# Eight-core post-layernorm block: the last token block's final normalisation computed with tokens on partitions

### What is the reference?

```python
def _layernorm(x, axis=-1, eps=1e-5):
    m = jnp.mean(x, axis=axis, keepdims=True)
    v = jnp.var(x, axis=axis, keepdims=True)
    return (x - m) / jnp.sqrt(v + eps)

scale = jnp.mean(jnp.abs(weight))                       # 2048 x 2048
w_t = jnp.clip(jnp.round(weight / (scale + EPS)), -1.0, 1.0)
ffn = einsum('bsi,oi->bso', x, w_t * scale) + bias

x = _layernorm(x + attn(x))      # attn: r,k,v,o and ck,cr,cv products, two inner layernorms
x = _layernorm(x + ffn(x))       # the fourth normalisation; x is 4 x 2048 x 2048 fp32
```

### What does the change do?

The last block's fourth normalisation is made with tokens on partitions, in three tiles of 128 tokens that overlap (they begin at 0, 128 and 214). TensorE takes chunks of S, S2, of x and of its squares as the stationary operand and one column of 1/2048 as the moving one: 24 such products leave partial means and mean squares, one token to a partition. S and S2 now end with chunk 13; chunks 14 and 15 enter as they are. VectorE adds up the partial sums, and variance, 1/sqrt and shift are 128x3. TensorE transposes x in 48 fp32 pieces of 128x128, four to a PSUM bank, and ScalarE and VectorE evict the banks in turn, with scale and shift for each partition. Rows of tokens are stored in half rows, of the last tile only the rows that are new. The last group of block 1's normalisation (two VectorE operations of 128x1368) moves ahead of the add of chunk 13.

```diff
--- before.py
+++ after.py
@@ -21,6 +21,7 @@
 EARLY = 12
 ROWS = (0, 128, 215)
 FIRST = 3
+TOK = (0, 128, W - 128)
 ABS = 5
 BEGIN = ((0, 0, 1, 7, 8, 10), (0, 0, 0, 0, 1, 3), (0, 0, 0, 0, 1, 3))
 TAIL = 4
@@ -147,7 +148,8 @@
           for w in ("r", "k", "v", "o", "ck", "cr", "cv")}
     wtf = nc.dram_tensor("wt_ffn", [SL, 128, CH, 128], F32, kind="ExternalInput").ap()
     vec_d = nc.dram_tensor("vecs", [128, 12, CH], F32, kind="ExternalInput").ap()
-    outB = nc.dram_tensor("outB", [3, 128, CH, XP], F32, kind="ExternalOutput").ap()
+    outB = nc.dram_tensor("outB", [2, 128, CH, XP], F32, kind="ExternalOutput").ap()
+    outR = nc.dram_tensor("outR", [W, D], F32, kind="ExternalOutput").ap()
     x1s = nc.dram_tensor("x1s", [3, 128, CH, XP], F32, kind="Internal").ap()
     wts = nc.dram_tensor("wts", [SL // 2, 128, 2, CH, 128], FP8, kind="Internal").ap()
 
@@ -165,6 +167,7 @@
             for b in range(2)]
     X = at("X", [128, 3, 17, XP], F32, 33024)
     Xh = at("Xh", [128, 3, 17, 2 * XP], BF16, 33024)
+    yr = [at(f"yr{t}", [128, D], F32, 33024 + 8192 * t) for t in range(3)]
     x4h = [at("x4a", [128, 3, 8, XP], F32, 103200), at("x4b", [128, 3, 8, XP], F32, 0)]
     GRID = 103456
     wsl = [at(f"wsl{j}", [128, CH, 128], BF16, GRID + 4096 * j) for j in range(16)]
@@ -222,6 +225,7 @@
     gx1 = at("gx1", [128, CH], F32, o_); o_ += 64
     gx2 = at("gx2", [128, CH], F32, o_); o_ += 64
     zs = at("zs", [128, CH, 2], F32, o_); o_ += 128
+    fin = at("fin", [128, 2, 3], F32, o_); o_ += 32
     S = [at(f"S{i}", [128, 2, 344], F32, first) for i, (first, _) in enumerate(S_at)]
     S2 = [at(f"S2{i}", [128, 2, 344], F32, second) for i, (_, second) in enumerate(S_at)]
 
@@ -331,7 +335,7 @@
     Z3_AT = {(4, 0): (7, 0), (6, 0): (7, 1), (8, 0): (7, 2), (10, 0): (7, 3),
              (13, 0): (8, 0), (15, 0): (8, 1), (1, 1): (8, 2), (3, 1): (8, 3),
              (9, 1): (9, 0), (11, 1): (9, 1), (13, 1): (9, 2), (15, 1): (9, 3),
-             (7, 2): (10, 0), (9, 2): (10, 1), (11, 2): (10, 2), (13, 2): (10, 3)}
+             (6, 2): (10, 0), (8, 2): (10, 1), (10, 2): (10, 2), (12, 2): (10, 3)}
 
     def wait_f8(e, s, b):
         i = 16 * b + s
@@ -346,6 +350,16 @@
         else:
             i = TAIL * b + s - SL + TAIL
             e.wait_ge(s_ca[i % 2], 16 * (i // 2 + 1))
+
+    LASTU = U[("f8", SL - 1, 2)]
+    Y_BANK = [P_SQ] + [(LASTU + 1 + i) % 6 for i in range(6)]
+
+    def fin_col(kind, t, i):
+        j = 4 * (3 * kind + t) + i
+        return ps[P_SUM][:, j:j + 1]
+
+    def y_bank(i):
+        return ps[Y_BANK[i % 7]]
 
     CVS = [key for key in ORDER if key[0] == "cv"]
 
@@ -397,12 +411,19 @@
             tern_store(t)
             if t + 2 < 32:
                 tern_load(t + 2)
-        for b in range(3):
+        for b in range(2):
             for g in range(4):
                 e.wait_ge(s_z, z_count(8 + b) + g + 1)
                 e.dma_start(out=outB[b, :, 4 * g:4 * g + 4, :], in_=x4(b, 4 * g, 4)).then_inc(s_out[g], 16)
+        for t in range(3):
+            skip = 256 - TOK[2] if t == 2 else 0
+            for h in range(2):
+                e.wait_ge(s_za, 5 + 2 * t + h)
+                e.wait_ge(s_zd, 6 + 2 * t + h)
+                e.dma_start(out=outR[TOK[t] + skip:TOK[t] + 128, 1024 * h:1024 * h + 1024],
+                            in_=yr[t][skip:128, 1024 * h:1024 * h + 1024]).then_inc(s_out[t], 16)
         for g in range(4):
-            e.wait_ge(s_out[g], 48)
+            e.wait_ge(s_out[g], 64 if g < 3 else 32)
 
     def pool_prog(e):
         def load(i):
@@ -567,6 +588,51 @@
             e.wait_ge(s_sf, 2 * (n - 3) + 2)
             e.matmul(ps[P_SQ][:, c0:343], ones[:, :], S2[S_SET[n]][:, 0, c0:343],
                      start=True, stop=True).then_inc(s_st, 1)
+
+        def last_stats():
+            one = ones[:, 0:1]
+            e.wait_ge(s_ab, 8)
+            e.wait_ge(s_fS, FOLD[(11, 6)] + 1)
+            for t in range(3):
+                for h in range(2):
+                    e.matmul(fin_col(0, t, h), S[S_SET[11]][:, h, 1 + TOK[t]:129 + TOK[t]], one,
+                             start=True, stop=True)
+            wait_f8(e, SL - 2, 2)
+            for t in range(3):
+                e.matmul(fin_col(0, t, 2), x4c(2, SL - 2)[:, 1 + TOK[t]:129 + TOK[t]], one,
+                         start=True, stop=True)
+            e.wait_ge(s_fQ, FOLD[(11, 6)] + 1)
+            for t in range(3):
+                for h in range(2):
+                    e.matmul(fin_col(1, t, h), S2[S_SET[11]][:, h, 1 + TOK[t]:129 + TOK[t]], one,
+                             start=True, stop=True)
+            f = FOLD[(11, 7)]
+            for i in range(2):
+                if i:
+                    wait_f8(e, SL - 1, 2)
+                    for t in range(3):
+                        e.matmul(fin_col(0, t, 3), x4c(2, SL - 1)[:, 1 + TOK[t]:129 + TOK[t]], one,
+                                 start=True, stop=True)
+                e.wait_ge(s_sq, SQI[(11, 7)] + 1 + i)
+                for t in range(3):
+                    mm = e.matmul(fin_col(1, t, 2 + i), sqt[:, f % 2, i, 1 + TOK[t]:129 + TOK[t]], one,
+                                  start=True, stop=True)
+            mm.then_inc(s_st, 1)
+
+        def last_rows():
+            for i in range(12):
+                t, j = i // 4, i % 4
+                if 0 < i < 7:
+                    e.wait_ge(s_ea, EV[ORDER[LASTU - 6 + i]])
+                elif i >= 7:
+                    if (i - 7) % 2:
+                        e.wait_ge(s_zd, 6 + (i - 7) // 2)
+                    else:
+                        e.wait_ge(s_za, 5 + (i - 7) // 2)
+                for c in range(4):
+                    tr = e.transpose(y_bank(i)[:, 128 * c:128 * c + 128],
+                                     x4c(2, 4 * j + c)[:, 1 + TOK[t]:129 + TOK[t]], ident[:, :])
+                tr.then_inc(s_lift, 1)
 
         def unit_begin(w, s, b):
             key = (w, s, b)
@@ -668,7 +734,8 @@
                 ln_stats(9)
             if key == ("f8", 3, 2):
                 ln_stats(10)
-        ln_stats(11)
+        last_stats()
+        last_rows()
 
     def scalar_prog(e):
         def rsqrt1(b, t0, t1):
@@ -924,10 +991,10 @@
         for b in range(3):
             for s in range(SL):
                 evict("f8", s, b)
-                if s % 2 and s + b > 1:
+                if (s, b) == (SL - 2, 2):
+                    square5(b, s - 1)
+                elif s % 2 and s + b > 1 and (s, b) != (SL - 1, 2):
                     square5(*((b, s - 2) if s > 1 else (b - 1, SL - 1)))
-                if (s, b) == (SL - 1, 2):
-                    square5(b, s)
                 if (s, b) in MATH_AT:
                     math(MATH_AT[(s, b)])
                 if b == 0 and 5 <= s < 13:
@@ -936,7 +1003,21 @@
                 if b == 1 and 1 <= s < 9:
                     x3(2, 2 * s - 2)
                     x3(2, 2 * s - 1)
-        math(11)
+        f = FOLD[(11, 7)]
+        e.wait_ge(s_fQ, f - 1)
+        for i in range(2):
+            wait_f8(e, SL - 2 + i, 2)
+            e.activation(sqt[:, f % 2, i, 1:343], x4c(2, SL - 2 + i)[:, 1:343], AF.Square).then_inc(s_sq, 1)
+        e.wait_ge(s_var1, 3)
+        e.activation(rstd[:, 0, :], var[:, 0, :], AF.Ln, bias=_f32(EPS_LN)).then_inc(s_ln1, 1)
+        e.wait_ge(s_ln1, 6)
+        e.activation(rstd[:, 0, :], rstd[:, 0, :], AF.Exp, bias=_f32(0.0), scale=_f32(-0.5)).then_inc(s_rs1, 1)
+        e.wait_ge(s_nmr, 6)
+        for i in range(0, 12, 2):
+            t, j = i // 4, i % 4
+            e.wait_ge(s_lift, 49 + i)
+            e.activation(yr[t][:, 512 * j:512 * j + 512], y_bank(i)[:, 0:512], AF.Identity,
+                         bias=nmr[:, 0, t:t + 1], scale=rstd[:, 0, t:t + 1]).then_inc(s_za, 1)
 
     def vector_prog(e):
         def math_var(n):
@@ -1261,21 +1342,31 @@
                 if (s, b) in Z3_AT:
                     n, g = Z3_AT[(s, b)]
                     z3(n, n % 3, g)
-                if s % 2 and s >= 3:
+                if (s, b) == (SL - 2, 2):
+                    fold4(9, "f8", b, 6)
+                elif s % 2 and s >= 3 and (s, b) != (SL - 1, 2):
                     fold4(9, "f8", b, s // 2 - 1)
                 if b and s == 1:
                     fold4(9, "f8", b - 1, 7)
                     fold_end(8 + b)
-        fold4(9, "f8", 2, 7)
-        fold_end(11)
-        math(11)
-        e.wait_ge(s_sq, SQI[(11, 7)] + 1)
-        lo = lo_of("f8", 2)
-        for g in range(5):
-            if g < 4:
-                scale_rows(11, x4(2, 4 * g, 4)[:, :, 1 + lo:343], 4)
-            if g > 0:
-                shift_rows(11, z_count(10) + g - 1, x4(2, 4 * g - 4, 4)[:, :, 1 + lo:343], 4)
+        e.wait_ge(s_st, 17)
+        e.reduce_sum(fin[:, :, :], ps[P_SUM][:, 0:24].rearrange("p (a t i) -> p a t i", a=2, t=3), AX.X,
+                     apply_absolute_value=False).then_inc(s_sf, 1)
+        e.wait_ge(s_sf, 17)
```

(17 more changed lines are left out.)

### What does the profiler show before the change?

One profiled execution on the slowest core, in us unless ns is written; L12 is line 12 of the kernel. 1 busy time (PEld: TensorE's weight loads), 2 busy tenths in 40 slices (PEclk: granted clock), 3 DMA queues, 4 the chain that ended last, 5 costly groups with the idle time before them and its releaser, 6 DMA issues.

```text
span 1025.5 us, 18683 instructions; the slowest of 8 cores (1014.8 to 1025.5 us)
## 1 busy us (share of the span) xinstructions
PE 944.9 (92%) x6326; PEld 630.0 (61%) x6326; DVE 566.0 (55%) x805; ACT 361.4 (35%) x661; POOL 228.0 (22%) x310
## 2 busy tenths in 40 slices
PE   1798899999999999989999799999999999999991
PEld 1465566666666666646666466666666666566660
DVE  4998941111213414438798766133565447588787
ACT  3867411344421120113425564311111114476440
POOL 2632420000000002000135634201020112333320
PEclk9898999999999999999999899999999999999995
DMA  8980146999966999964896027999999962654763
GB/s 202 221 197 2 21 65 119 224 243 238 244 124 120 172 227 184 196 194 183 155 196 117 2 77 174 207 227 213 217 224 233 190 132 35 186 82 70 186 152 131
DMA packets 49916, 163.64 MB, mean 160 GB/s; under 512 B 5536, under 2 KB 17056, under 8 KB 49056
## 3 DMA queue, kind: packets, MB, share of 16 engines
q0 software_dynamic: 27216, 81.34, 46.8%
q1 hardware_dynamic: 17424, 55.75, 18.4%
q10 hardware_dynamic: 5184, 25.36, 7.3%
HBM read 190.09 MB, written 21.10 MB: 206 GB/s over the span
## 4 chain that ended last, share of the span: by engine, by line
PE 71%; DVE 12%; issue 6%; DMA 6%; ACT 2%; DVEq 1%; POOL 0%; SPq 0%; ACTq 0%; POOLq 0%
PE ps L618 69%; DVE M L1011 5%; DMA wsl<-wt_o 4%; DVE X L962 1%; DMA rows<-xr 1%; DMA x4b<-tmp 1%; DVE S L1053 1%; DVE S L1050 1%; DVE x4b L962 1%; PE ps L565 1%; DVE X L1070 1%; PE ps L568 1%; PE ps L554 0%; DVE mb L1106 0%; DVE x4a L962 0%
## 5 line engine op out<-in xcount | busy, mean ns | idle before, releaser
L618 PE MATMUL ps<-M,wsl 128*128 128x342 bf16 (+1 forms) x2304 | 350.0, 312 | 4.1 <-DVE mb L1023 3.7
L618 PEld LDWEIGHTS ps<-M,wsl 128*128 128x128 bf16 x2304 | 228.0, 99 | 114.5 <-issue 6.0
L618 PE MATMUL ps<-mb,wsl 128*128 128x342 bf16 (+2 forms) x1536 | 229.3, 312 | 10.2 <-DVE mb L1106 5.1
L618 PE MATMUL ps<-Xh,wsl 128*128 128x342 bf16 (+1 forms) x1536 | 222.9, 308 | 0.0
L618 PEld LDWEIGHTS ps<-mb,wsl 128*128 128x128 bf16 x1536 | 150.4, 98 | 89.4 <-issue 13.2
L618 PEld LDWEIGHTS ps<-Xh,wsl 128*128 128x128 bf16 x1536 | 149.4, 97 | 73.4 <-issue 0.2
L618 PE MATMUL ps<-Xh,w 128*128 128x342 bf16 (+1 forms) x768 | 114.5, 310 | 1.6 <-ACT Xh L821 1.4
L1021 DVE TENSOR_TENSOR tmp<-ps,s_t 128x342 f32<-128x342 f32 (+1 forms) x41 | 21.0, 512 | 162.9 <-PE ps L618 127.4
L618 PEld LDWEIGHTS ps<-Xh,w 128*128 128x128 fp8e4 x768 | 75.5, 98 | 40.7 <-issue 4.4
L1011 DVE SCALAR_TENSOR_TENSOR M<-dif,vec,aT 128x342 bf16<-128x342 f32 (+1 forms) x144 | 89.9, 695 | 8.3 <-POOL dif L462 8.2
L762 ACT ACTIVATE r_t<-ps 128x342 f32<-128x342 f32 (+1 forms) x48 | 21.8, 454 | 135.9 <-PE ps L618 122.6
(11 more groups left out here) (115 smaller groups left out, 798.4 us busy)
## 6 DMA issues: line engine op xcount, KB each, us to landing
ffst<-wt_ffn SPq DMA_DIRECT2D x64, 512.0 KB, 12.0
X<-xB ACTq DMA_DIRECT2D x12, 688.0 KB, 16.1
x1s<-X ACTq DMA_DIRECT2D x12, 688.0 KB, 10.5
wsl<-wt_r POOLq DMA_DIRECT2D x16, 512.0 KB, 9.7
wsl<-wt_k POOLq DMA_DIRECT2D x16, 512.0 KB, 10.9
wsl<-wt_v POOLq DMA_DIRECT2D x16, 512.0 KB, 10.6
wsl<-wt_o POOLq DMA_DIRECT2D x16, 512.0 KB, 26.1
wsl<-wt_ck POOLq DMA_DIRECT2D x16, 512.0 KB, 16.6
```

What stands on the lines that cost most here:

```text
L618: mm = e.matmul(bank(key)[:, lo:W], lhs[:, k, :], rhs, start=(k == 0), stop=(k == CH - 1))
```

### How long did it take before?

| what | us |
|---|---|
| median of 3 runs (range) | 1032.5 (1030.03 to 1153.48) |
| the profiled execution, its own time | 1027.05 |
| its span, slowest core | 1025.5 |
| spans of the eight cores | 1014.8 to 1025.5 |
| TensorE busy with matmuls | 944.9 (92%) |
| VectorE busy | 566.0 (55%) |
| ScalarE busy | 361.4 (35%) |
| last f8 matmul ends, on the trace's clock | 998.2 |
| last VectorE operation ends | 1021.9 |

### What was predicted before the run?

After the last f8 matmul (998.2 us), VectorE's folds, statistics, passes and last store bound the end. Products to 1009, transposes to 1019 or 1017, eviction 0.8, store 2.8: end near 1021.5, not 1025.5; median 1028 us, 1021 to 1033.

### Faster or slower?

New time over old: 1.0107, so slower.

The changed kernel takes 1042.08 us (median of 21 runs), the one before 1032.75 us beside it (21 runs). The ratio is 1.0107, 95% interval 1.0087 to 1.0127: slower by 1.1%, about 11 us, where 4 us less were forecast. Three disturbed runs of each kernel, at 1076 to 1184 us, are in the medians and not in the ratio.

What follows compares the result with a forecast made beforehand.

Steps and rivals of the forecast that it cites:

- the last store: At the kernel's end, after the last eviction: about half of the earlier size, taking 2.8 us.
- The forecast tail: From the last f8 matmul to the end: 23.3 us, the end near 1021.5 in place of 1025.5 us.
- The direction of the rest: From the last f8 matmul to the last eviction: less work on the engines, 20.5 us forecast.
- The one-column products: 24 fp32 products on TensorE after the folds: 0.2 to 0.4 us each, from near 1001.4 to near 1009 us.
- the way to the other side: Every product costs 0.42 us at the low clock, slow eviction and store: median 1034 us; slower by over 2%, chance 0.01.
- the late end of the transposes: In the slow case, statistics end at 1012 and transposes at 1022 us, so the span ends near 1027.
- the transposes: 48 on TensorE after the products: 10.2 us slow or 5.3 fast, ending near 1019, or 1017 if the clock recovers midway.
- The low clock: TensorE's granted clock, expected to halve about three us after the matmuls stop, as in the kernel before.
- The store behind the evictions: The final store after the last eviction, sized at 2.8 us from about half of the earlier size.
- The small steps: Small statistics, some 2 us, hidden behind the first transposes; VectorE's last fold still ending near 1002 us.

### Why was the prediction wrong?

**The cause.** The change was to save 4 us and cost 11 us, and one step of the sum did that: the last store. The prediction said that it holds about half the bytes of the store before and so takes 2.8 us. Measured, 16.7 us pass between the last operation and the end (median of the cores), 3.6 us in the kernel before. The forecast tail, from the last matmul of the ffn product (f8) to the end, was 23.3 us and the measured one is 38.1 us; 13.9 of the 14.8 us between them are this store. Two half-row stores of 86 partitions, 344 KB each, were carried by two of the 16 DMA engines at 48 GB/s, while stores of 128 partitions went at about 400 GB/s. With the last tile stored as 128 rows, more bytes, the kernel took 1029.72 us, ratio 1.0005 to the kernel before. With the same 86 rows issued as 80 and 6 it took 1028.96 us, ratio 0.9994. The old kernel with only its last store cut into 86 and 42 partitions took 1039.07 us, ratio 1.0107 (1.0061 to 1.0153, 4 runs): a loss of the same size without the change. With 92 rows four engines worked, and it took 1033.91 us, ratio 1.0048.

The counts fit one rule: a store is cut into equal shares of whole partitions, and so uses the largest number up to 16 that divides them: 86 gives 2, 92 gives 4, 80 and 128 give 16. The packets under 512 B, of which a store of 128 partitions leaves 16, one of 92 leaves 4 and one of 86 leaves 2, bear it out: the stores of 80 and 6 partitions leave 22 together (16 + 6), those of 86 and 42 leave 16 (2 + 14), where the largest power of two would give 18 and 4. The Trainium skill, DMA: Bandwidth & Descriptors, section "Why a DMA increments its semaphore by 16 and not by 1", states this rule, for the slowest dimension of both sides of the copy. By that rule 86 rows get two engines and 92 get four; the traces agree, with shares of 0.12 and 0.25 of the engines' time. The prediction sized the store by its bytes and never asked what its shape does to the rate.

**The direction of the rest** was right but small. From the last f8 matmul to the last eviction the changed kernel needs 21.4 us (19.9 to 22.8 by core), the kernel before 23.7 us on every core. So the work on the engines did get shorter by 2.3 us, where the forecast has 3.2 (20.5 us). With the last rows stored as 128, or as 80 and 6, the whole tail is 26.4 to 26.7 us against 27.3: 0.6 to 0.9 us of the 4 forecast, which the timed runs can't tell from nothing (0.9994 and 1.0005, intervals 0.0018 and 0.0019 to either side).

**The one-column products** were sized at 0.2 to 0.4 us, done 10.8 us after the last f8 matmul. Each takes 0.43 us at the low clock (six from 1003.49 to 1006.05 us), all 24 took 10.0 us, behind a gap of 3.3 us: 13.3 us, 2.5 us late. A price of 0.42 us for each was named in the prediction as the way to the other side. The price came true; the late end of the transposes that was to follow from it did not, and the outcome was decided elsewhere.

**The low clock** was foreseen from the kernel before, and on the slowest core the changed kernel's products do run at a granted 0.50. The clock came back during the transposes, which then took 7.3 us where 8 to 10 were forecast; this gave back 1.7 us against the middle of that forecast, most of what the products lost. The idle gap is a part of the price and not the whole: with the last tile stored whole and 22 unused matmuls put into the gap, the granted clock still fell during the back-to-back one-column products, on all eight cores, but the products took 7.4 us instead of 10.2. The tail was then 23.7 us, and the kernel came to a ratio of 0.9972 (0.9953 to 0.9991), about 3 us faster than the kernel before.

**The store behind the evictions** was sized too low even where its shape is good: 4.7 us with the last tile stored as 128 rows, in place of 2.8. When the last operation ends, more than one store is still to be moved, in both kernels. In the kernel before it is about 1.1 MB (3.6 us at 318 GB/s), which is 1.6 of its stores of 688 KB. With the whole last tile it is about 1.5 MB (4.9 us at 310 GB/s), nearly three of its stores of 512 KB: the evictions end in a burst, each engine one bank per 0.85 us, so a half-row store is ready about every 0.85 us, while 512 KB at 400 GB/s need 1.3 us. The size of the last store alone does not give the time behind it.

**The small steps** held: the statistics of 128x3 took 1.6 us (1013.97 to 1015.6) and hid behind the first transposes, and VectorE's last fold ended 3.9 us after the last f8 matmul, where 3.8 was forecast. What moving block 1's group by one add is worth by itself no run shows.

### What carries over to other kernels?

Price a DMA by its shape first and by its bytes second: ask how many equal shares its partitions can be cut into, and where the count is awkward (86), store a few more rows so that the count is 128, or split off the remainder (80 and 6). Look at the busy share of the DMA engines in the stretch behind the last operation; a low share there with nothing else busy is the sign. When work moves to TensorE at the end of a kernel, take its prices at the low clock (here 0.43 us for a one-column product, not 0.22), and expect many products with one column not to keep the clock up.

### What was not expected of the hardware?

- A store of 86 partitions ran at 48 GB/s and one of 92 at 86 to 97 GB/s, where 80 and 128 partitions went at about 400 GB/s. Counted by their small packets, stores of 86, 92, 42 and 128 partitions used 2, 4, 14 and 16 engines, and stores of 80 and 6 together 22.
- The granted clock fell from 1.00 to 0.50 (2.4 to 1.2 GHz) while TensorE executed one-column fp32 products, with no pause longer than 0.11 us since the bf16 matmuls before them; it came back while it executed transposes of 128 columns.
- One fp32 product of 128x128 with one column takes 0.43 us at the low and 0.22 us at the full clock, twice an fp32 transpose of 128 columns (0.21 and 0.11 us): its one column does not make it cheap.
